# Mixture of experts, LoRA and two masked mixtures on one core: another order of products in a chunk

## What was changed

TensorE's queue: the down products of half 1 stand in a row, E4R3 comes right behind E3R7, and the next chunk's G0R1 goes ahead of the last up product U1R4. ScalarE's and VectorE's queues are ordered for it: `seed_y` and the hidden casts move to the end of a chunk, and `recombine` with the hidden steps behind the chunk's side work.

```diff
@@ ScalarE
+            seed_y(PLAIN)
+            split_sum(0, 3)
             for c in range(PLAIN, ALL):
-                seed_y(c)
-                if c == PLAIN:
-                    split_sum(0, 3)
-                else:
-                    hidden_high(c - 1, 1)
-                    hidden_high(c - 1, 0)
+                take_p5(c)
                 take_t0(c)
-                take_p5(c)
                 if c == PLAIN:
                     gate_up_high(3)
                 gelu_step(c, 0)
-                down_high(c)
                 if c + 2 <= LAST:
                     gate_up_high(c + 2)
+                down_high(c)
...
                 later_layers(c)
                 gelu_step(c, 1)
-            seed_y(LAST)
-            hidden_high(ALL - 1, 1)
-            hidden_high(ALL - 1, 0)
+                seed_y(c + 1)
+                hidden_high(c, 1)
+                hidden_high(c, 0)
+            take_p5(LAST)
             take_t0(LAST)
-            take_p5(LAST)
@@ VectorE
             def recombine(c):
-                seed_z(c)
                 dve.wait_ge(p7_done, fast(c))
                 dve.tensor_tensor(c22[:], bank_y[c % 2][:], p5[:], ALU.add).then_inc(c22_done, 1)
...
             for c in range(PLAIN, ALL):
-                if c > PLAIN:
-                    hidden_step(c - 1, 1)
-                    hidden_step(c - 1, 0)
-                    down_low(c - 1)
-                    hidden_low(c - 1, 1)
-                    if c == CHUNKS + 1:
-                        x1(0, *X1_ORDER[2])
-                    hidden_low(c - 1, 0)
-                if c == CHUNKS + 1:
-                    x1(0, *X1_ORDER[3])
-                recombine(c)
+                seed_z(c)
...
                 later_layers(c)
-            hidden_step(ALL - 1, 1)
-            hidden_step(ALL - 1, 0)
-            down_low(ALL - 1)
-            hidden_low(ALL - 1, 1)
-            hidden_low(ALL - 1, 0)
+                recombine(c)
+                hidden_step(c, 1)
+                down_low(c)
+                hidden_step(c, 0)
+                hidden_low(c, 1)
+                hidden_low(c, 0)
+                if c == CHUNKS:
+                    for t, k in X1_ORDER[2:]:
+                        x1(0, t, k)
@@ TensorE
+            def first_product(c):
+                gate_up_ready(c)
+                pe.wait_ge(gelu_done[0], c)
...
+                product_of(bank_x, G0, R1, c, True, False).then_inc(p1_done, 1)
...
+            first_product(PLAIN)
+            down(0, 0, (1,))
             for c in range(PLAIN, LAST + 1):
                 up = bank_y[c % 2]
-                gate_up_ready(c)
-                pe.wait_ge(gelu_done[0], c)
...
-                product_of(bank_x, G0, R1, c, True, False).then_inc(p1_done, 1)
...
                 product_of(bank_z, E1, R5, c, True, False).then_inc(p5_done, 1)
-                down(c - 2, 0, (1,))
...
                 product_of(up, E2, R6, c, False, False).then_inc(p6_done, 1)
                 product_of(bank_x, G1, R2, c, False, True).then_inc(gate_done[0], 1)
-                down(c - 1, 1, (0,))
+                down(c - 1, 1)
...
                 product_of(up, E3, R7, c, False, False).then_inc(p7_done, 1)
                 later_layers(c)
-                down(c - 1, 1, (1,))
-                down(c - 1, 0, (0,))
...
                 product_of(bank_z, E4, R3, c, False, True).then_inc(gate_done[1], 1)
+                down(c - 1, 0, (0,))
+                if c < LAST:
+                    first_product(c + 1)
+                else:
+                    down(c - 1, 0, (1,))
                 pe.wait_ge(c22_done, fast(c))
                 product_of(up, U1, R4 if c < LAST else LAST_R4, c, False, True).then_inc(up0_done, 1)
-            down(ALL - 1, 0, (1,))
+                if c < LAST:
+                    down(c - 1, 0, (1,))
```

More of the change, by code:

```diff
@@ L924, in gate_up_ready @@
                 pe.wait_ge(gul_done, c + 1)
+            def first_product(c):
+                gate_up_ready(c)
+                pe.wait_ge(gelu_done[0], c)
+                if c == CHUNKS:
+                    pe.wait_ge(xbl_done, 15)
+                if c == LAST:
+                    pe.wait_ge(xbl_done, 15 + len(X1_SPLITS))
+                product_of(bank_x, G0, R1, c, True, False).then_inc(p1_done, 1)
             def first_half():
```

## The program it belongs to

```python
g = jnp.einsum('bsh,hi->bsi', x, gate_w)                  # inner size 1024
u = jnp.einsum('bsh,hi->bsi', x, up_w)
mlp = jnp.einsum('bsi,ih->bsh', gelu(g) * u, down_w)      # shared expert + 2 chosen, weighted
x = x + mlp
x = x + base(x) + lora(x)                                 # LoRA weighted per batch
x = x + einsum('bnt,bot->bno', x, sum_g y[b,g] * weight[g] * mask) + bias     # layer 2
x = x + einsum(...) + bias                                                    # layer 3, the same form
```

## The kernel as it stood

| | before |
|---|---|
| time, median of 3 runs (lowest to highest) | 390.41 us (390.34 to 390.62) |
| profiled execution: its own time / its span | 390.39 us / 388.6 us |
| TensorE (PE) busy | 384.4 us, 99% |
| VectorE (DVE) busy | 324.3 us, 83% |
| ScalarE (ACT) busy | 263.2 us, 68% |
| GpSimd (POOL) busy | 84.6 us, 22% |
| granted TensorE clock | full in all 40 slices |
| PE's waits in all | 1.5 us, three of them |
| DVE's longest idle group | 31.7 us ahead of `seed_z` (L667), ended by ACT's `take_p5` |

### One profiled run, no edit

One profiled execution on the slowest core, in us unless ns is written; L12 is line 12 of the kernel. 1 busy time (PEld: TensorE's weight loads), 2 busy tenths in 40 slices (PEclk: granted clock), 3 DMA queues, 4 the chain that ended last, 5 costly groups with the idle time before them and its releaser, 6 DMA issues.

```text
span 388.6 us, 5899 instructions
## 1 busy us (share of the span) xinstructions
PE 384.4 (99%) x1718; PEld 317.0 (82%) x1718; DVE 324.3 (83%) x515; ACT 263.2 (68%) x478; POOL 84.6 (22%) x152
## 2 busy tenths in 40 slices
PE   8999999999999999999999999999999999999997
PEld 4878888888888888888888888888888888888886
DVE  4978899899899888888978888998897867898764
ACT  6677667767777666675677667566676666777645
POOL 0446212211311221221131113112211122211000
PEclk9999999999999999999999999999999999999999
DMA  5931212312222232231231113222211111200005
GB/s 189 333 116 55 68 42 68 101 50 68 88 63 67 62 116 67 73 105 42 68 82 42 40 40 89 90 67 62 62 40 43 41 54 47 64 16 16 13 16 201
DMA packets 19856, 28.84 MB, mean 74 GB/s; under 512 B 2672, under 2 KB 9456, under 8 KB 19824
## 3 DMA queue, kind: packets, MB, share of 16 engines
q1 hardware_dynamic: 19248, 27.73, 23.2%
q10 hardware_dynamic: 576, 0.73, 0.6%
HBM read 26.36 MB, written 2.10 MB: 73 GB/s over the span
## 4 chain that ended last, share of the span: by engine, by line
PE 92%; DMA 3%; SPq 3%; POOL 1%; issue 1%; ACT 0%; DVE 0%; ACTq 0%; POOLq 0%
PE gate L913 11%; PE gate L914 11%; PE gate L915 11%; PE acc L913 11%; PE acc L914 11%; PE acc L915 11%; PE up_odd L914 4%; PE up_odd L915 4%; PE up_odd L913 4%; PE up_even L914 4%; PE up_even L913 4%; PE up_even L915 4%; DMA gu_raw<-w_gate_up 2%; DMA x<-xT 1%; SPq L318 1%
## 5 line engine op out<-in xcount | busy, mean ns | idle before, releaser
L417 ACT ACTIVATE gelu<-gate 128x512 f32<-128x512 f32 x96 | 58.2, 607 | 49.8 <-PE gate L915 49.8
L357 POOL TENSOR_TENSOR gu_raw<-gu_raw 128x256 f32<-128x256 f32 x47 | 34.9, 742 | 260.3 <-DVE h_low L661 237.3
L913 PE MATMUL gate<-xb_high,gu_high 128*128 128x512 f32 x194 | 75.6, 390 | 0.2 <-ACT gelu L417 0.2
L915 PE MATMUL gate<-xb_low,gu_high 128*128 128x512 f32 x194 | 75.5, 389 | 0.0
L914 PE MATMUL gate<-xb_high,gu_low 128*128 128x512 f32 x194 | 75.5, 389 | 0.0
L913 PE MATMUL acc<-h_high,dn_high 128*128 128x512 f32 x192 | 74.9, 390 | 0.0
L914 PE MATMUL acc<-h_high,dn_low 128*128 128x512 f32 x192 | 74.8, 390 | 0.0
L915 PE MATMUL acc<-h_low,dn_high 128*128 128x512 f32 x192 | 74.7, 389 | 0.0
L667 DVE TENSOR_TENSOR gate<-gate,t 128x512 f32<-128x512 f32 x47 | 32.9, 699 | 31.7 <-ACT p L451 31.7
L632 DVE TENSOR_TENSOR gu_low<-gu_raw,gu_high 128x896 fp32r<-128x896 f32 (+1 forms) x49 | 52.8, 1080 | 0.4
L402 ACT CAST gu_high<-gu_raw 128x896 fp32r<-128x896 f32 x47 | 45.3, 964 | 1.4 <-POOL gu_raw L360 1.4
(11 more groups left out here) (164 smaller groups left out, 671.2 us busy)
## 6 DMA issues: line engine op xcount, KB each, us to landing
gu_raw<-w_gate_up SPq DMA_DIRECT2D x48, 256.0 KB, 2.8
dn_raw<-w_down SPq DMA_DIRECT2D x48, 128.0 KB, 2.0
g<-mix SPq DMA_DIRECT2D x16, 256.0 KB, 2.9
x<-xT SPq DMA_DIRECT2D x2, 512.0 KB, 7.0
outT<-y SPq DMA_DIRECT2D x4, 256.0 KB, 2.0
x<-xT ACTq DMA_DIRECT2D x2, 256.0 KB, 4.2
x<-xT SPq DMA_DIRECT2D x2, 256.0 KB, 4.6
m<-masks SPq DMA_DIRECT2D x1, 512.0 KB
```

The lines of the kernel that those rows point to most:

```text
L357: step(pool.tensor_tensor(gu_raw[:, s, E1:E3 + 1, :], gu_raw[:, s, U1:G0 + 1, :], gu_raw[:, s, U0:U0 + 1, :].to_broadcast([P, 2, P]), ALU. ...
L417: act.activation(gelu[:, t, :], (bank_x, bank_z)[t][:], ACT.Gelu_apprx_tanh).then_inc(gelu_done[t], 1)
L913: pe.matmul(out, w_high, v_high, start=start, stop=False, skip_group_check=True)
L915: return pe.matmul(out, w_high, v_low, start=False, stop=stop, skip_group_check=True)
```

## Expected

The prediction took TensorE, busy 99% of the span, to bound the kernel. Losses of 17, about 4, about 4 and 6 us summed to 31, taken as 29, giving 419.5 us, between 407 and 430.

## Measured

Change in run time: +8.3%.

| | before | after |
|---|---|---|
| time, median (lowest to highest) | 390.41 us (389.78 to 390.62, 5 runs) | 422.73 us (422.38 to 424.10, 5 runs) |
| ratio to before, 95% interval | | 1.0834 (1.0815 to 1.0853) |
| profiled execution: its own time / its span | 390.39 / 388.6 us | 422.69 / 420.9 us |

The change made the kernel 32.3 us slower. These rows of the page after answer the table of before: the busy times, the granted clock by slice, and the groups where idle time has appeared. The last numbers of a group are its idle time and what ended it.

The account below looks back on a forecast made before the run.

Parts of the forecast that it names:

- The direction: Whole kernel: TensorE, busy 99% with 1.5 us of waits, can hardly gain; slower by over 0.2% had chance 0.93.
- The chain: From first gate's last pass to `c`: ready at 139.9, last up product due at 139.10, about 0.7 us lost per chunk.
- The sum: Losses added over four groups of chunks: 31 us of estimate, of which 29 was taken.
- 24 chunks with two side operations: Chunks 8 to 20, 23, 24, 30 to 34, 42 to 45: 0.7 us each, 17 us.
- the router's: Chunks 4 to 7, with the router's small steps: about 4 us lost.
- masks and wide splits: Chunks 21, 22, 26, 27, 35 to 37, with masks and wide splits: about 4 us lost.
- the fold products: Chunks 28, 29, 38, 39, 41: VectorE waits for them and ScalarE's copy ahead of `recombine`; about 1.2 us each, 6.
- may overlap better than counted: Side work over all groups: some might overlap more than estimated, so 29 us was taken instead of 31.
- The room without side work: Chunks with no side operation ahead of `recombine`: 0.6 us left before the last up product is due.

## Looking back

### Why the prediction was right

**The main cause.** The changed kernel takes 422.73 us for 390.41, ratio 1.0834 (1.0815 to 1.0853), because VectorE does `recombine` behind a chunk's side work, and TensorE's last up product waits for it. Moving `recombine` alone ahead of the side work, with everything else as changed, gave 393.52 us. Moving it alone behind the side work in the kernel before gave 474.06 us. The new order of products isn't the cause: it stood unchanged in the kernel that took 393.52 us, and with the next chunk's first product put back behind the last up product the changed kernel became slower, 452.9 us.

**The direction.** The prediction said that a TensorE busy 99% of the span, with 1.5 us of waits, can hardly gain from another order and can only get new waits. So it was: the starts show 25.7 us of new waits for `c`.

**The chain.** From rows of before, the prediction added up gelu, `gu_high`, `gu_low`, two mix terms and `c` from the end of the first gate, found 139.9 us where the last up product was due at 139.10, and put the lateness at about 0.7 us. The trace after has that product at 150.42 against 149.77, 0.65 us late. The durations of the kernel before held after the change (gelu hands on after 0.50 us for 0.49, two mix terms after 1.33 for 1.41); what stood between them was idle time that the new order creates (0.82 us of VectorE ahead of `gu_low`), and the chain had it by starting from the gate.

The instructions did not become slower by more than 1%: the rows of gelu have a mean of 598 ns for 607, those of `gu_low` 1087 for 1080. The product that `recombine` reads had ended 1.8 us before `recombine` began: VectorE did not let it pass the work ahead, though nobody was waiting for that. The Trainium skill says the same under "TensorE: Matmul & The Clock Gate", section "Architectural detail: the array is 16× 32×32, not 1× 128×128": ScalarE and VectorE are strict first in, first out. The trace agrees, with that 1.8 us.

**The sum.** By groups of chunks the prediction had 17 us for 24 chunks with two side operations, 4 for the router's, 4 for masks and wide splits, 6 for the fold products, 31 in all. Measured were 17.8, 3.8, 4.0, 5.6, and 1.1 us in the rest: 32.3. For the fold products it named the mechanism as well, and in chunk 28 VectorE idles 0.20 us for such a product and 0.68 us for ScalarE's copy of it ahead of `recombine`.

**What was off.** From 31 the prediction went down to 29, as some side work "may overlap better than counted". None did on balance: the groups that it counted measured 31.2 us. The forecast of 419.5 us is 3.2 us low by that step and by the 1.1 us of the other chunks. And the 0.7 us per chunk of two side operations was made up differently: 0.59 us of wait on average (14.1 / 24), and 0.15 us because TensorE starts slowly after a wait, a term that the prediction didn't have. The 17 us came out right because other errors stood against that: for two mix terms the chain gave 0.8 us, which the prediction rounded to 0.7, and the trace has 0.65; and most of these chunks have a shorter pair of operations, with 0.38 to 0.59 us of wait. That they nearly cancelled was luck.

**The room without side work.** The prediction took it that without side work ahead of `recombine` 0.6 us of room is left. In the changed kernel's chunk 25, which has none, it was 0.73 us. But in the kernel with `recombine` ahead of the side work `c` ended only 0.28 us before its product started (142.09 against 142.37), since ScalarE started gelu later: 0.58 us behind the end of the gate's last pass instead of 0.03, as the copies `p` and `t` ahead of it had come later. That kernel remained 3.1 us above before. Which part of it belongs to which wait was not tried on the chip; by the times between starts 2.4 us lie in the chunks, mostly in those where `h_low`, the low part of the hidden values, ends just as the first down product is due.

### What to carry to other kernels

For every operation whose result the busiest engine waits for, write down when its inputs are there, when it is due, and what stands ahead of it in its own queue; work without a deadline goes behind it. Count the slack in products between the last input and the waiting product: here one product was worth 0.68 us in each chunk, and two side operations of 0.7 us overdrew the room. When an order is changed on three engines, place each queue anew: with the new orders on TensorE and ScalarE, the best of three places for `recombine` was neither the old one, right behind `seed_z` (400.41 us), nor the new one behind the side work (422.73 us), but the one between, behind `gate_up_low` (393.52 us).

### What the runs showed of the hardware that was not expected

**A wait of TensorE costs more than its length.** Behind a wait the starts stand 0.34, then 0.24 and 0.23 us apart, until they are back at 0.227, and the chunk behind the wait takes 0.11 to 0.18 us more than the waits account for. This holds for waits of 0.38 us as of 1.34 us, and for 1.92 us in the kernel with only `recombine` moved (9.55 - 7.48 - 1.92 = 0.15). Forty waits of the changed kernel make 6 of its 32 us. The weight loads show a part of it. In the kernel before the load starts 0.22 us before its matmul, which was at 138.42:

```profile
138.20 0.19 PEld L913 LDWEIGHTS up_odd<-xb_high,gu_high 128*128 128x128 f32 x1
```

In the changed kernel the load waits as well, and starts with its matmul at 150.42:

```profile
150.42 0.19 PEld L902 LDWEIGHTS up_odd<-xb_high,gu_high 128*128 128x128 f32 x1 [0.91 <-DVE c L667]
150.53 0.19 PEld L903 LDWEIGHTS up_odd<-xb_high,gu_low 128*128 128x128 f32 x1
```

The Trainium skill, "TensorE: Matmul & The Clock Gate", section "Architectural detail: the array is 16× 32×32, not 1× 128×128", says that the queue of TensorE can pull weight loads ahead of running matmuls. The row of before agrees with that, 0.22 us ahead, and the row of after shows the load held back together with its matmul.

TensorE need not even wait to pay for it. In chunk 22 of the changed kernel `c` ended at 190.41, so the matmul started on time, 0.23 us behind the one before, but its load was no longer 0.22 us ahead:

```profile
190.46 0.19 PEld L902 LDWEIGHTS up_even<-xb_high,gu_high 128*128 128x128 f32 x1 [0.26 <-DVE c L667]
```

```profile
190.24 0.39 PE L904 MATMUL gate<-xb_low,gu_high 128*128 128x512 f32 x1
190.47 0.49 PE L902 MATMUL up_even<-xb_high,gu_high 128*128 128x512 f32 x1
190.80 0.40 PE L903 MATMUL up_even<-xb_high,gu_low 128*128 128x512 f32 x1
```

The next start came 0.33 us later instead of 0.23, with no wait in any PE row. With `c` 0.28 us ahead, as in the kernel that has `recombine` before the side work, the starts stayed 0.22 to 0.24 us apart. So a result for TensorE was early enough here with 0.28 us to spare and not with 0.06. Why the next ten starts are a little wide too isn't shown.

**Busy time of TensorE rose without more work.** The same 1718 matmuls have 384.4 us before and 397.2 us after, as a row that follows a wait is longer (0.50 for 0.39 us) and overlaps less. The Trainium skill, "Perfetto Trace Analysis", section "Identifying the Most-Contended Engine", calls matmul busy time a poor measure of how near a kernel is to its limit, and names the share of peak arithmetic and the busy share of the weight loads instead. Here the weight loads' share fell from 82% to 74%, about as the span grew (388.6 / 420.9 = 0.92), while PE's share fell only from 99% to 94%.

**The granted clock fell in the kernels that waited most.** In the kernel before and in the changed one the page gives a full clock in all slices. With only `recombine` moved (474.06 us) the clock fell twice to the lower of its two levels, 1.2 GHz, from 73.5 to 76.9 us and from 227.1 to 230.5 us; with the first product put back (452.9 us) it fell once, from 360.6 to 364.0 us. In these stretches it is given as 0.50. The clock by slice (in tenths, where 9 stands for 0.9 and more; two slices are at 8) and two matmuls of the first fall, both of the kernel with only `recombine` moved:

```profile
PEclk9999998999999999999899999999999999999999
```

```profile
74.34 0.63 PE L915 MATMUL up_odd<-xb_low,gu_high 128*128 128x512 f32 x1
74.77 0.63 PE L913 MATMUL gate<-xb_high,gu_high 128*128 128x512 f32 x1
```

The starts stand 0.43 us apart there instead of 0.23, and each fall cost 1.6 us. Before the first one TensorE had waited 2.3 us for `c` in each of three chunks of 9.9 us; before the others the last wait was 1.9 and 2.0 us. Most waits of that length were followed by no fall, so the waits alone don't tell when it comes.

**The start of a run can differ by 2 us.** In the profiled execution of the kernel with `recombine` ahead of the side work, which took 394.82 us where its other runs took 393.09 to 393.58, the first matmuls stand 0.43 us apart until 10 us, as here. In the kernel before they are at 0.25 us and less from 6.3 us on.

```profile
7.32 0.63 PE L934 MATMUL gate<-xb_high,gu_low 128*128 128x512 f32 x1
7.74 0.63 PE L934 MATMUL up_even<-xb_high,gu_low 128*128 128x512 f32 x1
8.17 0.63 PE L934 MATMUL gate<-xb_high,gu_low 128*128 128x512 f32 x1
```

The granted clock is given as 1.00 for that stretch. But the rows are those of the fall above, where it is given as 0.50: 0.63 us long and 0.43 us apart. The lower level is therefore the likely reason, though no figure of the clock shows it.
